# Two buffers for q and k parts, pair stacks loaded by chunk, and a spread reload of x

**Trace summary.** The page is one execution under the profiler, slowest core; times in us unless marked ns, Lnnn a source line. Parts: engine busy times, 40 slices in busy tenths (PEclk is TensorE's granted clock), DMA queues, the critical chain, the costliest instruction groups (busy, mean ns, idle before and its releaser), DMA issues.

```text
span 1981.8 us, 41600 instructions
## 1 busy us (share of the span) xinstructions
PE 1801.2 (91%) x16576; PEld 862.0 (43%) x16576; DVE 1563.3 (79%) x1891; ACT 1352.1 (68%) x2702; POOL 310.4 (16%) x631
## 2 busy tenths in 40 slices
PE   5930999999999999999999999999999999879997
PEld 5810333333433333334433333443333333468886
DVE  6640899998888999987899998878998676367764
ACT  3310677888777888887778888877887788634542
POOL 4200310000121000001210000112000001124533
PEclk9955999999999999999999999999999899989999
DMA  6741000010001001100010001001100200000000
GB/s 218 240 116 52 2 1 2 2 40 27 2 9 42 18 2 23 28 18 2 26 30 13 2 25 41 2 2 33 34 2 18 70 1 2 2 1 21 21 21 22
DMA packets 42119, 61.19 MB, mean 31 GB/s; under 512 B 7960, under 2 KB 23704, under 8 KB 41560
## 3 DMA queue, kind: packets, MB, share of 16 engines
q1 hardware_dynamic: 33304, 51.01, 8.5%
q10 hardware_dynamic: 8640, 7.74, 1.2%
HBM read 37.10 MB, written 20.97 MB: 29 GB/s over the span
## 4 chain that ended last, share of the span: by engine, by line
PE 76%; DVE 8%; ACT 6%; DMA 5%; SPq 3%; issue 2%; ACTq 0%; POOL 0%; DVEq 0%
PE ps L851 28%; PE ps L778 22%; PE ps L798 11%; DVE mx L1053 4%; ACT prob L617 4%; PE ps L915 3%; PE ps L933 3%; DMA qs<-shift 3%; PE ps L831 2%; DMA qk_parts<-parts 2%; PE ps L789 2%; ACT acc_s L623 2%; PE ps L718 1%; PE ps L901 1%; SPq L400 1%
## 5 line engine op out<-in xcount | busy, mean ns | idle before, releaser
L1053 DVE TENSOR_REDUCE mx<-ps 128x2 f32<-128x1024 f32 (+3 forms) x1152 | 1287.6, 1136 | 246.0 <-PE ps L798 151.5
L617 ACT ACTIVATE prob<-ps 128x512 f32<-128x512 f32 (+3 forms) x2304 | 1168.0, 561 | 376.5 <-PE ps L778 343.2
L851 PE MATMUL ps<-prob,vh 128*17 128x256 f32 x8704 | 683.3, 380 | 13.3 <-ACT acc_s L623 13.0
L778 PE MATMUL ps<-qs,ks 50*128 50x512 f32 (+3 forms) x2304 | 609.4, 477 | 71.4 <-DMA qs<-shift 49.1
L798 PE MATMUL ps<-ks,qs 48*128 48x512 f32 (+3 forms) x2304 | 497.0, 394 | 37.9 <-DVE parts L1009 30.6
L778 PEld LDWEIGHTS ps<-qs,ks 50*128 50x128 f32 x2304 | 247.8, 184 | 567.9 <-ACT prob L617 458.8
L851 PEld LDWEIGHTS ps<-prob,vh 128*17 128x17 f32 x8704 | 144.4, 95 | 320.1 <-ACT prob L617 165.5
L798 PEld LDWEIGHTS ps<-ks,qs 48*128 48x128 f32 x2304 | 241.9, 189 | 53.2 <-issue 31.0
L505 POOL TENSOR_SCALAR_AFFINE_SELECT prob<-prob 128x256 f32<-128x256 f32 x256 | 104.1, 406 | 557.8 <-ACT prob L617 556.5
L533 POOL TENSOR_TENSOR h_lo<-h_raw,h_hi 128x512 fp32r<-128x512 f32 x64 | 91.7, 1442 | 131.1 <-ACT h_hi L668 129.5
L485 POOL CAST negm_hi<-negm 128x8 fp32r<-128x8 f32 x64 | 12.1, 190 | 516.1 <-ACT prob L617 337.5
(11 more groups left out here) (97 smaller groups left out, 1095.1 us busy)
## 6 DMA issues: line engine op xcount, KB each, us to landing
qk_parts<-parts SPq DMA_DIRECT2D x32, 512.0 KB, 4.3
qs<-qk_parts SPq DMA_DIRECT2D x98, 64.0 KB
ks<-qk_parts SPq DMA_DIRECT2D x98, 64.0 KB
x<-in_L_attn_x SPq DMA_DIRECT2D x8, 512.0 KB, 5.9
qs<-shift SPq DMA_DIRECT2D x256, 2.0 KB
x_sb<-in_L_attn_x ACTq DMA_DIRECT2D x8, 512.0 KB, 7.7
out_dram<-y SPq DMA_DIRECT2D x8, 512.0 KB, 2.9
qs<-qk_parts SPq DMA_DIRECT2D x96, 32.0 KB
```

The lines of the kernel that those rows point to most:

```text
L617: nc.scalar.activation(prob[:, s // 2 % QUADS_IN_RING, h, s % 2, col:CH], bank(EXP_BANK + n % EXP_BANKS)[:, col:CH], ACT.Exp).then_inc(sco ...
L778: mm(bank(EXP_BANK + n % EXP_BANKS)[:, col:CH], ks[p % 2][row:row + AUG, j * P:(j + 1) * P], qs[p % 2][row:row + AUG, c * CH + col:(c + 1) ...
L851: last = mm(bank(ACC_BANK)[group:group + HD + 1, first:end], vh[:, 2 * jq + k, 2 * p + h, :], prob[:, q % QUADS_IN_RING, h, k, first:end], ...
L1053: v.tensor_reduce(mx[:, u % 2, :, t, b], ps[:, at:at + 2, 0:cols], axis=AX.X, op=ALU.max).then_inc(ring_read, 1)
```

**Timings so far.**

| what | value |
|---|---|
| median of three runs | 1990.52 us (1988.29 to 1992.61) |
| the profiled execution's own time | 1983.52 us |
| its span in the trace | 1981.8 us |
| TensorE busy | 1801.2 us, 91% |
| VectorE busy | 1563.3 us, 79% |
| ScalarE busy | 1352.1 us, 68% |
| TensorE busy, slices 1 to 4 of 40 (49.5 us each), in tenths | 5, 9, 3, 0 then 9 from slice 5 on |
| stores of parts | 32 of 512 KB, median 4.3 us to landing |

**Reference program.**

```python
q, k, v = (heads(ln(x) @ W + b) for W, b in ((Wq, bq), (Wk, bk), (Wv, bv)))
scores = where(causal, q @ k.T / sqrt(16), -100000.0)       # per head
attn = heads_joined(softmax(scores) @ v) @ Wo + bo
x = x + ln(attn)
x = x + ln(relu(ln(x) @ W1 + b1) @ W2 + b2)                 # W1: 256 x 1024
```

**Modification.** SyncE, ScalarE, VectorE and TensorE programs are touched. `parts` becomes two buffers used by alternate chunks; the second lies in the memory of `qs[1]`, the stack of pair 1, which is not needed until pair 1. After chunk c's parts are issued for storing, SyncE issues the eight loads of chunk c - 1 of pair 0's stack (384 KB), once the stores of that chunk have landed. TensorE waits for each chunk of the stack by itself, and starts the maxima when all but the last two splits are done. Pair 1's stack is loaded in eight parts at every eighth step of pair 0, as that of the later pairs already was at the steps of the pair before. The eight reloads of x by ScalarE for the last stage, issued together before, are issued one by one every eighth step of the last pair. `SPLITS` is 4, `STACK_DMAS` is 8, `NP` is 8, `C` is 8.

```diff
@@ -195,7 +195,7 @@
-            parts = sb("parts", [P, 2 * KD, PARTS, CH], fp32r, early)
+            early_parts = sb("parts", [P, 2 * KD, PARTS, CH], fp32r, early)
...
@@ -212,6 +212,7 @@
+        parts = [early_parts[:, :, :, :], qs[1].rearrange("p (n s q) -> p n s q", n=SPLITS, s=PARTS)]
 
...
@@ -252,12 +253,12 @@
-        parts_stored = [sem(f"parts_stored{n}") for n in range(SPLITS)]
+        parts_stored = [[sem(f"parts_stored{b}_{n}") for n in range(SPLITS)] for b in range(2)]
         v_filled = sem("v_filled")
         v_evacuated = sem("v_evacuated")
         dve1 = sem("dve1")
 
-        first_stack_in = sem("first_stack_in")
+        first_stack_in = [sem(f"first_stack_in{b}") for b in range(2)]
         stack_in = [sem(f"stack_in{b}") for b in range(2)]
         ring_filled = sem("ring_filled")
...
@@ -344,9 +345,8 @@
-        def load_residual(eng):
-            for c in range(C):
-                eng.dma_start(tiles(x_sb, c), tiles(x_v, c)).then_inc(xres_in, 16)
+        def load_residual(eng, c):
+            eng.dma_start(tiles(x_sb, c), tiles(x_v, c)).then_inc(xres_in, 16)
 
 
         @block.sync
...
@@ -358,8 +358,8 @@
                 for n in range(SPLITS):
 
                     sp.wait_ge(qk_low, SPLITS + c * SPLITS + n + 1)
-                    dst = scratch[n // KD, :, (n % KD) * P:(n % KD + 1) * P, bass.ds(c * CH, CH)]
-                    sp.dma_start(f32(dst.rearrange("s p n -> p s n")), f32(parts[:, n])).then_inc(parts_stored[n], 16)
+                    dst = scratch[n // KD, :, (n % KD) * P:(n % KD + 1) * P, c * CH:(c + 1) * CH]
+                    sp.dma_start(f32(dst.rearrange("s p n -> p s n")), f32(parts[c % 2][:, n])).then_inc(parts_stored[c % 2][n], 16)
 
             load_x(0, 0)
             load_x(1, 1)
@@ -370,13 +370,6 @@
                     for rows in range(2):
                         sp.dma_start(dst[at * HALF_P:(at + 1) * HALF_P, rows, :],
                                      src[rows * HALF_P:(rows + 1) * HALF_P, :]).then_inc(rows_in, 16)
-            with sp.Fori(0, C // 2 - 1) as it:
-                for b in range(2):
-
-                    sp.wait_ge(xn_ready, it * 2 + b + 1)
-                    load_x(it * 2 + b + 2, b)
-                    store_parts(it * 2 + b)
-
             def load_stack(p, loaded, first=0, end=C):
 
                 b, cols = p % 2, slice(first * CH, end * CH)
@@ -400,21 +393,31 @@
                         sp.dma_start(f32(dst), f32(src)).then_inc(shift_in[u % 2], 16)
 
 
-            for first, end in ((0, C - 2), (C - 2, C)):
-                for c in range(max(first, C - 2), end):
-                    store_parts(c)
+            def load_first(c):
 
                 for n in range(SPLITS):
-                    sp.wait_ge(parts_stored[n], 16 + end * 16)
-                load_stack(0, stack_in[0] if first else first_stack_in, first, end)
-            load_stack(1, stack_in[1])
+                    sp.wait_ge(parts_stored[c % 2][n], (c // 2 + 2) * 16)
+                if c > 1:
+                    sp.wait_ge(first_stack_in[c % 2], c // 2 * STACK_DMAS * 16)
+                load_stack(0, first_stack_in[c % 2], c, c + 1)
+
+            for c in range(C):
+                if c + 2 < C:
+
+                    sp.wait_ge(xn_ready, c + 1)
+                    load_x(c + 2, c % 2)
+                store_parts(c)
+                if c:
+                    load_first(c - 1)
+            load_first(C - 1)
             for s in range(-PROLOGUE, NS + TAIL):
                 if s in shift_at:
                     send_shift(shift_at[s])
-                p = UNITS[STEPS[s][0]][0] if 0 <= s < NS else 0
-                if p and p + 1 < NP and (s - step_of[p * C] - 2) % 8 == 0 and s < step_of[p * C] + 8 * C:
+                p = UNITS[STEPS[s][0]][0] if 0 <= s < NS else NP
+                if p + 1 < NP and (s - step_of[p * C] - 2) % 8 == 0 and s < step_of[p * C] + 8 * C:
                     at = (s - step_of[p * C]) // 8
-                    sp.wait_ge(score_read, exp_slot[step_of[p * C]])
+                    if p:
+                        sp.wait_ge(score_read, exp_slot[step_of[p * C]])
                     load_stack(p + 1, stack_in[(p + 1) % 2], at, at + 1)
 
 
...
@@ -424,7 +427,8 @@
-                sp.wait_ge(stack_in[b], (1 + (NP // 2 - 1) * C) * STACK_DMAS * 16)
+                sp.wait_ge(stack_in[b], (NP // 2 - 1 + b) * C * STACK_DMAS * 16)
+                sp.wait_ge(first_stack_in[b], C // 2 * STACK_DMAS * 16)
 
 
...
@@ -568,13 +572,13 @@
-            def evacuate_qk(c):
+            def evacuate_qk(c, b, it):
                 for n in range(SPLITS):
                     act.wait_ge(qk_filled, c * SPLITS + n + 1)
 
-                    act.wait_ge(parts_stored[n], (c + 1) * 16)
+                    act.wait_ge(parts_stored[b][n], (it + 1) * 16)
                     bias = (bqs_t, bk_t)[n // KD][:, n % KD:n % KD + 1]
-                    nc.scalar.activation(parts[:, n, 0, :], bank(2 + n), ACT.Identity, bias=bias).then_inc(qk_high, 1)
+                    nc.scalar.activation(parts[b][:, n, 0, :], bank(2 + n), ACT.Identity, bias=bias).then_inc(qk_high, 1)
 
             act.wait_ge(const_ready, FIRST_CONSTS)
...
@@ -644,8 +648,9 @@
-                    if s == step_of[(NP - 1) * C]:
-                        load_residual(act)
+                    at = s - step_of[(NP - 1) * C]
+                    if at >= 0 and at % 8 == 0 and at // 8 < C:
+                        load_residual(act, at // 8)
                 if 0 <= s + PROLOGUE < len(W3_PIECES):
                     high_weights(s + PROLOGUE)
...
@@ -807,9 +812,9 @@
                 u, t, b = ENTRIES[e]
                 p, c = UNITS[u]
                 if u % C == 0 and t == 0 and b == 0 and p:
-                    pe.wait_ge(stack_in[p % 2], (1 + p // 2 * C) * STACK_DMAS * 16)
-                if p == 0 and c == C - 2 and t == 0 and b == 0:
-                    pe.wait_ge(stack_in[0], STACK_DMAS * 16)
+                    pe.wait_ge(stack_in[p % 2], (p - p // 2) * C * STACK_DMAS * 16)
+                if p == 0 and t == 0 and b == 0:
+                    pe.wait_ge(first_stack_in[c % 2], (c // 2 + 1) * STACK_DMAS * 16)
                 if entry_slot[e] >= RING_SLOTS:
                     pe.wait_ge(ring_read, entry_slot[e] - RING_SLOTS + 1)
 
...
@@ -855,9 +860,8 @@
-            pe.wait_ge(qk_low, SPLITS + C * SPLITS)
+            pe.wait_ge(qk_low, SPLITS + C * SPLITS - 2)
             pe.wait_ge(xT_copied, KD * C)
-            pe.wait_ge(first_stack_in, STACK_DMAS * 16)
             pe.wait_ge(rows_in, 8 * 16)
             for s in range(-PROLOGUE, NS + TAIL):
                 if s == 0:
...
@@ -878,6 +882,8 @@
+                    if shift_at[s] == 0:
+                        pe.wait_ge(qk_low, SPLITS + C * SPLITS)
                     turn_shift(shift_at[s])
 
 
...
@@ -1001,12 +1007,12 @@
-            def split(c):
+            def split(c, b):
 
                 for n in range(SPLITS):
                     bias = (bqs_t, bk_t)[n // KD][:, n % KD:n % KD + 1]
                     dve.wait_ge(qk_high, c * SPLITS + n + 1)
-                    v.scalar_tensor_tensor(parts[:, n, 1, :], bank(2 + n), bias, f32(parts[:, n, 0, :]), ALU.add,
+                    v.scalar_tensor_tensor(parts[b][:, n, 1, :], bank(2 + n), bias, f32(parts[b][:, n, 0, :]), ALU.add,
                                            ALU.subtract).then_inc(qk_low, 1)
 
             def add_v_bias(c):
```

More of the change, by code:

```diff
@@ L592, in _, with chunk1 @@
             act.wait_ge(bias_scaled, 1)
-            def chunk1(c, b, last=False):
+            def chunk1(c, b, it, last=False):
                 if not last:
                     deviation(c + 1)
-                evacuate_qk(c)
+                evacuate_qk(c, b, it)
                 if not last:
@@ L602, in _ @@
                 for b in range(2):
-                    chunk1(it * 2 + b, b)
-            chunk1(C - 2, 0)
-            chunk1(C - 1, 1, last=True)
+                    chunk1(it * 2 + b, b, it)
+            chunk1(C - 2, 0, C // 2 - 1)
+            chunk1(C - 1, 1, C // 2 - 1, last=True)
             def high_weights(n):
@@ L1022, in chunk1 @@
                     layer_norm1(c + 1, 1 - b, it + 1 + b, links)
-                split(c)
+                split(c, b)
                 add_v_bias(c)
-            for n in range(SPLITS):
-                dve.sem_inc(parts_stored[n], 16)
+            for b in range(2):
+                for n in range(SPLITS):
+                    dve.sem_inc(parts_stored[b][n], 16)
             dve.sem_inc(out_stored, 16)
```

**Forecast.** It took two stretches of idle TensorE, before the maxima and before the first shift row, as the bound. 1990.5 - 77.7 (waits) + 14 (longer chunks) = 1926.8 us; it predicted 1928 us, range 1910 to 1952.

**After the run.** Change in run time: -3.7%.

The changed kernel takes 1919.91 us (median of 4 runs, 1917.93 to 1931.65) against 1991.57 us of the kernel before in the same sessions (1988.29 to 1997.63). The ratio is 0.963, with a 95% interval of 0.9602 to 0.9658. The profiled execution took 1920.78 us, with a span of 1919.1 us. The execution of before that was profiled, 1983.52 us, was 8 us quicker than the median of before, so the two traces account for 62.7 of the 71.7 us.

What follows compares the result with a forecast made beforehand.

Steps and rivals of the forecast that it cites:

- two removed waits: TensorE between projections and attention: 30.58 us for the last chunk's split and 47.10 us for the first shift row, together 77.7 us.
- longer chunks: Projections: 384 KB more to load per chunk grows each by some 2 us, 14 us over seven chunks.
- The maxima that stay: The run-ahead maxima, 20.7 us between the two waits, stay on the path; the last chunk's load fits beneath them.
- The two engines: Projections: if half of each chunk's added load falls on two DMA engines at 54 GB/s, these need about 3.5 us more.
- The reload of x: Spreading x's reload for the last stage over the last pair's steps was counted as nothing.

**Why the prediction came true, and where its steps were off.**

The forecast was 1928 us, a gain of about 63 us as two removed waits (77.7 us) less 14 us of longer chunks (the sum itself gave 1926.8); measured was 1919.9 us, a gain of about 72 us.

- **The main cause.** TensorE stood still twice between the projections and the attention because of what stood ahead of it in SyncE's program. It waited 47.10 us for the first shift row, which was issued behind the 3 MB of pair 1's stack; in the changed kernel it waits 2.06 us. Ahead of the maxima (the "first score product" that the prediction names there is the first of the maxima) it waited 30.58 us for the last chunk's split (VectorE's low part of q and k), whose buffer was held by stores queued behind pair 0's stack; now it doesn't wait. Together 75.6 us of the predicted 77.7 went. The rows below, of the chain of waits of the kernel before (start, us, what), show the store that lands after 23.79 us and the evacuation (ScalarE's high part) that follows it at once, then the last issue of pair 1's stack load, the first shift row's issue, and a shift row's landing after 37.95 us. Two runs show the larger part to be a cause of its own: with pair 1's stack deferred and nothing else changed the kernel took 1946.0 us and the second wait was zero; with pair 1's stack put back whole into the changed kernel it took 1963.1 us and the wait was 50.21 us. In the first of the two runs the wait for the split stayed, 30.66 us, so it goes only with the rest of the change; no run has the second buffer, the chunked loads or the earlier start of the maxima alone, so their shares are open.

```profile
101.89 23.79 DMA qk_parts<-parts
...
125.76 0.70 ACT parts L577
...
147.05 4.78 SPq L389
...
151.87 1.21 SPq L400
...
157.03 37.95 DMA qs<-shift
```

- **The maxima that stay.** 20.7 us were kept in the sum; they took 20.0 us.
- **The longer chunks.** The size was near, 11.3 us in place of 14. The step that failed is its mechanism, that half of the added 384 KB per chunk overloads two DMA engines and each of seven chunks grows by 2 us. (The loads with a two-part source are 256 of the 384 KB, two thirds and not half.) The first chunks stayed at 9.2 us, the next took 11.0 and the three behind it about 12.2. What sets this is SyncE's program together with x's late landings: four stores, one x and eight stack loads in a row, with x of the chunk after next issued behind the stack loads and landing 8 to 10 us later. From the first store at 59.80 us to the end of x's issue at 70.09 us SyncE issued nearly without a gap for 10.3 us, against 9.22 us of TensorE's work per chunk; then it waited 2.2 us for the next chunk's split. With the stack loads issued by GpSimd a chunk was back at 9.22 us, with the same bytes, and the kernel took 1908.6 us (an interval that overlaps the changed kernel's). With x ahead of the stack loads the maxima started 6.3 us earlier, but the first shift row was sent only 0.5 us earlier, as SyncE's program was as long: 12.24 us from one chunk's first store to the next's, nearly all of it issuing. The Trainium skill, "DMA: Bandwidth & Descriptors", in "Issuing engines are not separate DMA queues", says that issuing from several engines saves only the sequencer's time, "which is usually small relative to the DMA itself". In this trace it isn't small: 10.3 us of issuing per chunk stand beside median landings of 8.3 to 9.5 us of the x loads and stores it starts.
- **The two engines.** That stack loads crowd onto two DMA engines, as the prediction had it, was part of the reason. The stack loads cut into twelve of 16 rows let x land in 4.8 us instead of 8.3, but SyncE's issues then filled 11.6 us per chunk, and the kernel took 1913.6 us, not clearly less than 1919.9. The Trainium skill, "DMA: Bandwidth & Descriptors", in "Why a DMA increments its semaphore by 16 and not by 1", says that a transfer is cut over as many engines, up to 16, as divide the slowest dimension of both sides. By that rule a source of 2 x 16 rows gets two engines; the trace agrees, with a share of 0.13 of sixteen, that is 2.1, while pair 1's stack drips at 54 GB/s. How the 3 us per chunk divide between issue time and late landings stays open, since moving the loads to GpSimd's queue changed both.
- **The reload of x.** The prediction counted it as nothing; this term was mis-sized. In the kernel before the last six of eight issues held ScalarE for 6.57 us, TensorE idled 5.93 us and then ran at the lower clock (0.50, 1.2 GHz). In the traces the changed kernel gains 8.37 us there. With the reload put back together it took 1930.8 us, 11 us more, and its trace is 11.1 us longer in that stretch.
- **What came back unforeseen.** After the first score product TensorE's clock stayed at 0.50 (1.2 GHz) until about 152 us, 22 us later, where before it rose after about 11 us; in that stretch of pair 0 the changed kernel loses 3.75 us. The run that differs only in the reload of x, over a thousand microseconds later, had the full clock from about 138 us on, 9 us after its first score product, and lost nothing there (it was 67.09 us ahead at both of the first two units): this cost differs from run to run of the same instructions. Between these units three traces of this case take 11.5 us, the kernel before among them, and five 15.2 to 18.4 us. A second fall of the clock goes with 2.69 us lost at pair 1's start. The last stage took 2.99 us more, of which 2.1 us lie in its first 12 us, where the clock was 0.50 for about 6 us and stayed at 1.00 in the kernel before; what made the clock lower was not tried.

By the traces the gain is 62.7 us, 1 us from the predicted 63.7. That it came so near is luck, as misses cancel in it: the uncounted reload gave 8.4 us, the smaller growth of the chunks 2.7 and the maxima 0.7, while the shift rows' remaining wait took 2.1, and the attention lost 7.6 besides the reload and the last stage 3.0. Of the other 9 us of the measured 71.7, 8.1 lie between the profiled execution of before (1983.52 us) and its median (1991.57 us), and 0.9 between that of the changed kernel (1920.78 us) and its own (1919.91 us).

**What to carry to other kernels.**

When one engine issues all transfers, read its program as one more pipeline: its issues per stage have to fit beneath the compute of the stage (here 10.3 us of issues against 9.22 us), and a small urgent transfer must not be issued behind megabytes that nobody needs yet. Deferring pair 1's stack by a few lines was worth 47 us in a run of its own. The second buffer and the chunked loads are worth about 30.6 - 11.3 = 19 us by the traces, which is an estimate, as no run has them alone. The spread reload was worth 8 us by the traces and 11 us when it was undone. Cutting the loads with a short outer dimension into more of 16 rows let x land in 4.8 us instead of 8.3, but each cut costs issue time: with four more issues SyncE's program took 11.6 us per chunk.

**What was not expected of the hardware.**

- Issuing a transfer is not free of the queue's state: the same four loads of one head's part of a stack took SyncE 3.86 us in the changed kernel at 108.44 us (0.90 + 0.62 + 1.14 + 1.20) with stores under way, and 1.93 us at 118.10 us (0.31 + 0.61 + 0.60 + 0.41) once the stores had landed. On ScalarE six issues of 512 KB took 6.57 to 7.53 us, while one alone took 0.39 us.
- TensorE's granted clock fell in the middle of the attention: in the changed kernel it was 0.64 at 384 to 388 us and 0.51 at 388 to 392 us, where the kernel before, at the same place of its program, had 1.00. The executions of the kernel before range from 1983.52 us at a mean clock of 0.965 to 2005.24 us at 0.951, so its time goes with the clock; why the clock differs is not shown.
